# Where the lower half of h starts within a 256-byte line, and how wide the linear layer's first matmul is

### Which function is being tuned?

```python
for l in range(L):                                   # L = 2
    m_left = jnp.einsum('bsh,oh->bso', h, W_left[l])
    m_right = jnp.einsum('bsh,oh->bso', h, W_right[l])
    u_left = jnp.einsum('bih,bjh->bij', h, m_left) / temper
    u_right = jnp.einsum('bih,bjh->bij', h, m_right) / temper
    u = u_left * adj_tri + u_left * diag_mask + u_right * jnp.swapaxes(adj_tri, 1, 2)
    delta_exp_u = jnp.exp(u) * adj
    attention = delta_exp_u / (jnp.sum(delta_exp_u, axis=2, keepdims=True) + 1e-10)
    h_lin = jnp.einsum('bsh,oh->bso', h, W_lin[l]) + b_lin[l]
    h = jax.nn.relu(_layer_norm(jnp.matmul(attention, h_lin), ln_a[l], ln_b[l]))
return _layernorm(x + h)
```

### Which lines change?

The buffers of `placed` take a start for each part. All keep theirs but the lower part of `ht`, which goes from 0 to 32 elements, 128 bytes, behind the beginning of a line. The first matmul of the linear layer has 256 columns instead of 258; that of the projection keeps its 258.

```diff
-    FURTHER_LIN = 2
...
-        def placed(name, start, *dims):
+        def placed(name, starts, *dims):
-            def one(part):
+            def one(part, start):
...
-            return {"hi": one("hi"), "lo": one("lo")}
+            return {part: one(part, start) for part, start in zip(("hi", "lo"), starts)}
...
-        ht = placed("ht", 0, (HALVES, NH * S), (NH, S), (S, 1))
+        ht = placed("ht", (0, LINE // 2), (HALVES, NH * S), (NH, S), (S, 1))
...
-                        wide = S + FURTHER_LIN if i == 0 and k == 0 and a == b else S
-                        nc.tensor.matmul(proj[i][:, 0:wide], ht[a][:, s.half, k, i * P:(i + 1) * P],
-                                         wt[b][:, s.layer, k, 0:wide],
+                        nc.tensor.matmul(proj[i][:, 0:S], ht[a][:, s.half, k, i * P:(i + 1) * P],
+                                         wt[b][:, s.layer, k, 0:S],
```

More of the change, by code:

```diff
@@ L110, in one @@
                 return view
-            return {"hi": one("hi"), "lo": one("lo")}
-        wr = placed("wr", LINE // 4, (L, NH * H), (NH, H), (NH, P), (P, 1))
-        wl = placed("wl", LINE // 4, (L, NH * H), (NH, H), (NH, P), (P, 1))
-        ht = placed("ht", 0, (HALVES, NH * S), (NH, S), (S, 1))
+            return {part: one(part, start) for part, start in zip(("hi", "lo"), starts)}
+        wr = placed("wr", (LINE // 4, LINE // 4), (L, NH * H), (NH, H), (NH, P), (P, 1))
+        wl = placed("wl", (LINE // 4, LINE // 4), (L, NH * H), (NH, H), (NH, P), (P, 1))
+        ht = placed("ht", (0, LINE // 2), (HALVES, NH * S), (NH, S), (S, 1))
         wt_g = {part: sb(f"wt_g_{part}", [P, NH * ROW + S + LINE], F32R)[:, 3 * LINE // 4:3 * LINE // 4 + NH * ROW + S]
@@ L122, in build @@
         g = {part: rows[:, :, L * H:ROW] for part, rows in wt_g_rows.items()}
-        hl = placed("hl", 0, (NS, 7 * LINE), (HL, 1))
-        pt = placed("pt", 3 * LINE // 4, (NS, S), (S, 1))
+        hl = placed("hl", (0, 0), (NS, 7 * LINE), (HL, 1))
+        pt = placed("pt", (3 * LINE // 4, 3 * LINE // 4), (NS, S), (S, 1))
         w_stage = sb("w_stage", [P, 3, NH, H])
```

### Where does the old version spend its time?

The page is one execution under the profiler, slowest core; times in us unless marked ns, Lnnn a source line. Parts: engine busy times, 40 slices in busy tenths (PEclk is TensorE's granted clock), DMA queues, the critical chain, the costliest instruction groups (busy, mean ns, idle before and its releaser), DMA issues.

```text
span 942.2 us, 21285 instructions
## 1 busy us (share of the span) xinstructions
PE 929.5 (99%) x7738; PEld 928.4 (99%) x7738; DVE 773.8 (82%) x1750; ACT 555.6 (59%) x1217; POOL 406.9 (43%) x422
## 2 busy tenths in 40 slices
PE   9999999999999999999999999999999999999995
PEld 9999999999999999999999999999999999999995
DVE  6887998778987889878897789877898778987787
ACT  4665656655656656566556555565665665565565
POOL 2322564335642356324563236532465325553252
PEclk9999999999999999999999999999999999999998
DMA  8853244333452343514345252533416343262201
GB/s 174 202 118 75 57 107 108 84 74 80 84 141 52 74 90 75 152 43 83 77 90 141 52 86 62 133 98 67 97 35 151 80 83 81 48 150 85 51 2 67
DMA packets 306008, 85.01 MB, mean 90 GB/s; under 512 B 268272, under 2 KB 305904, under 8 KB 305904
## 3 DMA queue, kind: packets, MB, share of 16 engines
q1 hardware_dynamic: 305360, 83.27, 39.2%
q10 hardware_dynamic: 544, 0.39, 0.1%
HBM read 58.46 MB, written 25.17 MB: 89 GB/s over the span
## 4 chain that ended last, share of the span: by engine, by line
PE 98%; DVE 1%; issue 0%; POOL 0%; ACT 0%; POOLq 0%; DVEq 0%
PE both L459 28%; PE both L473 14%; PE ctx_ps L514 14%; PE proj L459 14%; PE both L494 14%; PE both L488 14%; PE spare L543 0%; PE ctx_ps L521 0%; PE spare L423 0%; PE spare L551 0%; DVE masked L825 0%; POOL out_inv L1037 0%; DVE stats L854 0%; PE both L547 0%; DVE zy L865 0%
## 5 line engine op out<-in xcount | busy, mean ns | idle before, releaser
L1033 POOL TENSOR_TENSOR std<-moments,half 128x2 f32<-128x2 f32 x64 | 82.8, 1294 | 231.6 <-DVE moments L859 231.6
L1042 POOL TENSOR_TENSOR hl_lo<-hl_full,hl_hi 128x384 fp32r<-128x384 f32 x126 | 130.8, 1050 | 92.5 <-ACT hl_hi L621 92.5
L626 ACT ACTIVATE expd<-masked 128x256 f32<-128x256 f32 x128 | 53.6, 419 | 95.9 <-DVE masked L829 95.9
L473 PE MATMUL both<-wt_g_hi,ht_hi 128*128 128x256 f32 (+1 forms) x384 | 106.6, 278 | 0.0
L459 PE MATMUL both<-ht_hi,wr_hi 128*128 128x256 f32 (+1 forms) x384 | 106.3, 278 | 0.3 <-issue 0.3
L473 PE MATMUL both<-wt_g_hi,ht_lo 128*128 128x256 f32 x384 | 106.4, 277 | 0.0
L473 PE MATMUL both<-wt_g_lo,ht_hi 128*128 128x256 f32 x384 | 106.2, 277 | 0.0
L494 PE MATMUL both<-wt_g_lo,ht_hi 128*128 128x256 f32 x384 | 106.2, 277 | 0.0
L488 PE MATMUL both<-wt_g_hi,ht_hi 128*128 128x256 f32 x384 | 106.1, 276 | 0.0
L488 PE MATMUL both<-wt_g_hi,ht_lo 128*128 128x256 f32 x384 | 106.1, 276 | 0.0
L488 PE MATMUL both<-wt_g_lo,ht_hi 128*128 128x256 f32 x384 | 106.1, 276 | 0.0
(11 more groups left out here) (130 smaller groups left out, 3375.8 us busy)
## 6 DMA issues: line engine op xcount, KB each, us to landing
z_rows<-zy SPq DMA_DIRECT2D x32, 384.0 KB, 2.6
tiles<-z_rows SPq DMA_DIRECT2D x128, 96.0 KB, 3.1
tiles<-in_x SPq DMA_DIRECT2D x124, 96.0 KB, 3.3
x_res<-in_x SPq DMA_DIRECT2D x31, 384.0 KB, 4.1
out<-zy SPq DMA_DIRECT2D x31, 384.0 KB, 3.2
adj_tiles<-in_adj SPq DMA_DIRECT2D x128, 64.0 KB, 2.7
adj_stage<-in_adj SPq DMA_DIRECT2D x32, 256.0 KB, 3.7
w_stage<-in_L_gnn_W_lin SPq DMA_DIRECT2D x2, 576.0 KB, 5.9
```

What stands on the lines that cost most here:

```text
L473: nc.tensor.matmul(proj[i][:, 0:wide], ht[a][:, s.half, k, i * P:(i + 1) * P], wt[b][:, s.layer, k, 0:wide], start=(k == 0 and a == b), st ...
L626: nc.scalar.activation(expd[:, j, :], masked[:, j, j * P:j * P + S], ACT.Exp, scale=1.0 / TEMPER).then_inc(exp_ready, 1)
L1033: nc.gpsimd.tensor_tensor(std[:, :], moments[:, :, 1], half[:, :], ALU.pow).then_inc(std_ready, 1)
L1042: nc.gpsimd.tensor_tensor(hl["lo"][:, i, 0:H], hl_full[:, i, :], hl["hi"][:, i, 0:H].bitcast(F32), ALU.subtract).then_inc(hl_lo_ready, 1)
```

### How long did it take before?

| | before |
|---|---|
| median of 3 runs | 944.9 us (944.66 to 945.46) |
| the profiled execution, its time / its span | 943.91 us / 942.2 us |
| granted TensorE clock, mean | 0.997 |
| TensorE (PE) busy | 929.5 us, 99% |
| VectorE busy | 773.8 us, 82% |
| ScalarE busy | 555.6 us, 59% |
| GpSimd busy | 406.9 us, 43% |
| DMA | 85.01 MB, mean 90 GB/s |

### What did the forecast say?

TensorE was taken to bound the kernel. From 944.9 us, 0.06 for the two removed columns and 0.4 for half the gap were subtracted, giving about 944.4 us, with 941.5 to 947.5 us to hold 8 times in 10.

### Did it help?

New time over old: 1.0187, so slower.

| | before | after |
|---|---|---|
| median | 944.81 us (4 runs) | 962.19 us (4 runs, 961.41 to 963.45) |
| the profiled execution, its time / its span | 943.91 / 942.2 us | 962.08 / 960.3 us |
| one slot, mean of 59 slots of the trace | 14353 ns | 14647 ns |
| its projection, 54 matmuls | 6131 ns | 6360 ns |
| its context, 12 | 2083 ns | 2114 ns |

The kernel is slower: the ratio after to before is 1.0187, 95% interval 1.0175 to 1.0200. The rows by part are sums of the distances from one matmul's start to the next, averaged over the 59 slots that have exactly these 120 matmuls (the first slots also transpose weights). A slot is 293 ns longer, and 59 times that is 17.3 us of the 18.1 us between the spans; of the rest 0.6 us lie ahead of those slots and 0.3 us behind them.

What follows compares the result with a forecast made beforehand.

Steps and rivals of the forecast that it cites:

- TensorE bounds the kernel: Whole kernel: 98% of the chain that ended last is PE, so only a change in the distance between matmuls counts.
- the cost of the shift: 36 matmuls of a slot with the lower h: the shift itself should cost or bring nothing, judged by lines crossed.
- The part on lines crossed: Eight lines instead of seven in 36 matmuls; the scores' third columns already touch eight at 112 ns each, not longer.
- a gap of some 13 ns: Behind the wide matmul: first two distances sum to 0.24 us, where two at 113.3 ns would be 0.227.
- half of 0.8 us: Linear layer's first matmul: the gap going with the further columns gives 0.8 us over 64 slots; 0.4 us was taken.
- The slower side that was named: 36 matmuls with shifted lower h: 1 ns each, 2.3 us over 64 slots, 947.2 us; chance of over 0.2% slower 0.24.

### Why was the prediction wrong?

The main cause of the 17.4 us by which the kernel became slower (944.8 to 962.2 us) is the projection of each slot. It streams the upper part of h twice and the lower once, over and over; with the lower part 128 bytes further in its line, two of every three matmuls start at another place in a line than the one ahead. Its 54 distances rose from 113.5 to 117.8 ns on average, 229 ns in a slot; what ran behind it lost another 64 ns (context 31, linear layer 33). The whole slot is 293 ns longer. This is shown from four sides: with the lower part moved by a whole line of 256 bytes instead of half of one the projection took 6131 ns, as before the change; with both parts shifted by half a line it took 6135 ns; with the same matmuls put in an order with 12 changes of start instead of 36 it took 6245 ns instead of 6360; and with the upper part streamed in place of the lower one the kernel took 943.7 us, as before.

- That TensorE bounds the kernel, so that only the distance between matmuls counts, held. PE is busy in all of 800 us of both traces at a granted clock of 1.00, and starts 6555 matmuls instead of 6689.
- The shift gives 36 matmuls of a slot one line more, and rows with as many lines are not longer, so the prediction put the cost of the shift at nothing. This step failed: the shift alone cost 19.5 us, 963.7 us against 944.2. The part on lines crossed is true: with both parts shifted all 54 matmuls of the projection stream five lines at 113.6 ns on average. But it looked at each matmul by itself. The rows compared had neighbours with the same start, and the shift takes just that away.
- Behind the linear layer's wide first matmul stood a gap of some 13 ns; the prediction let it go with the two further columns and took half of 0.8 us for it. This was the second failure. The gap is not tied to the columns: with the narrow first matmul and the six matmuls of the upper part put ahead of the three of the lower one in the projection, the linear layer took 2055 ns, as before, and its first four distances 468 ns, as before (116.6, 121.7, 115.8, 114.1 against 117.5, 120.8, 115.8, 114.2). The gap stands where the streamed start changes, which was a hint to ask what the shift does at the 36 places of a slot where it makes such a change. A mere 11 ns, the loss at the head of the projection, times 36 would have been 396 ns in a slot: too much, since in the projection the next change comes before the stream has settled, but far outside of the range and on the right side. And taking the two columns away, with h left on its line, did not save 0.4 us but cost 13.6: linear layer and scores stayed at 117.8 ns for all 54 matmuls.
- The slower side that was named was 1 ns in each of the 36 matmuls with the lower part, from streamed and held operands that meet differently in memory, for 947.2 us. The side was right, place and size were not: the scores, with 12 of those 36, did not change (4084 and 4085 ns), and the projection's matmuls with the upper part became as long as the others.
- The two halves of the change are not to be added. The shift alone took 963.7 us and the narrow matmul alone 957.7, 19.5 and 13.6 us above before; together they make 17.4. With the shift, linear layer and scores settle at 113.3 ns behind a narrow first matmul as well, and the narrow matmul then saves a little: the linear layer took 2088 ns with it and 2108 with the wide one.

What stays open is why a stream of matmuls can rest at 113.3 or at 117.8 ns, and what brings it back. Each change of start may add its own cost, or the changes may only hold the stream at the slow distance: the changed projection's mean is that same 117.8 ns, and with both parts shifted one slot of 59 ran its projection at 117.7 ns with no change in it. The place of the held parts matters too. In every kernel here that held them 128 bytes apart, linear layer and scores came back to 113.3 ns; they stayed slow in two of those that held both at the same place in a line (both at 0 behind a narrow first matmul, both at 32 elements behind a wide one). That is a pattern of these runs and not a shown cause. Other shifts than half a line and a whole one were not tried.

### What carries over to other kernels?

In a TensorE-bound stream, read the distances from start to start at the seams, where operands change, and ask how often the change would create such a seam; a cost seen once a slot can come 36 times. Try the starts of consecutively streamed operands at the same place in a 256-byte line (128 bytes apart cost 19.5 us here, 256 bytes nothing), or group the passes by operand so that the stream has time to settle (this gave back some 11 of the 17.4 us). And when a matmul's odd width seems worth nothing by its columns, take it away alone and look at the distances far behind it.

### What did the runs show of the hardware?

- Matmuls of 256 columns at a granted clock of 1.00 have two lasting distances here, 113.3 and 117.8 ns. Two columns in one matmul decided between them for the next 54 (6139 ns in linear layer and scores with 258 columns, 6361 with 256, both parts of h on a line). In the slow one the distances repeat in threes, 117.5, 117.5, 118.4 ns, and the two parts together took 6360 or 6361 ns in each of 59 slots, which speaks against chance contention.
- With six matmuls that stream the upper part at 0 followed by three that stream the lower one at 32 elements, the three took 118.3, 117.5, 117.5 ns, and behind the change back the next took 116.7, 115.8, 114.2 and then 113.3 ns. A whole line between the two parts cost nothing (944.3 us beside 944.2).
- The Trainium skill, TensorE: Matmul & The Clock Gate, section Back-to-back issue gap, gives 262 cycles for 256 columns as the gap of an isolated matmul, by an estimate from it 109.2 ns at 2.4 GHz. No stretch of the streams here reached that; 113.3 ns is 272 cycles and 117.8 ns is 283, and the measurement decides.
- Where the held operand lies went with the distance, too: with the lower part of h held at 0 and a narrow first matmul the scores took 4243 ns, with it held at 32 elements, and the projection streaming only the upper part at 0, they took 4084. The Trainium skill, TensorE: Matmul & The Clock Gate, section Step-by-step: what each phase is for, says that streamed and held operands are read through two independent ports, so that loading the next weights takes no read bandwidth from the running matmul. No run here measures bandwidth; the two numbers bear on the distance from one matmul to the next, which changed although the scores streamed the same operand from the same place. So they do not contradict the two ports, but show that the placement of a held operand can count.
